# Two-layer graph network: x1 of layer 0 two groups further behind its transposes, shift and y in the next iteration, run sums added three groups behind

## The chip, the cores and the metric

The kernel runs on one core of one Trainium2 chip. The metric is the device time of one execution in microseconds. Engines are named as in the profile: PE is TensorE (PEld its weight load), DVE is VectorE, ACT is ScalarE, POOL is GpSimd, SP is SyncE. A number such as L957 is a line of the kernel before.

## The reference

Input are 12,500 nodes of 128 features, 200,000 edges sorted by their target node, and 50 features for each edge. Two layers follow each other.

```python
h = relu(layernorm(x))
agg = segment_sum(h[src], dst, 12500)          # layer 0
x = x + agg @ W_rel.T + b_rel + h @ W_root.T

h = relu(layernorm(x))                         # layer 1
ew = silu(edge_attr @ We1 + be1) @ We2 + be2
agg = segment_sum(h[src] * ew, dst, 12500)
x = x + h + silu(agg @ Wn1 + bn1) @ Wn2 + bn2
```

## The kernel before, in words

**Tiles.** An edge tile is 128 edges, a block four tiles, a group (`g`) three blocks, so 12 tiles; the sixth and last group of an iteration has two blocks. The edges are cut into 23 iterations (`it`) of six groups. The nodes are cut into groups of 512 for the node update, one for each iteration from the second on, of nodes whose edges are all summed by then.

**Layer 0, edges.** POOL gathers the rows `h[src]` of an iteration with 68 indirect DMAs (L354), 12 a group; a group's rows are overwritten when DVE has picked the group of the iteration before. Because the edges are sorted, a tile's edges mostly belong to few target nodes. DVE's `run_sums(g)` does three pairs of instructions for each group: L894 multiplies all rows of a group by a mask of one of three runs, L900 sums over the tiles into a `run_sum` buffer. TensorE's `run_sums(i, g)` (L405) multiplies the three sums with one-hot matrices into one of three PSUM banks `run_seg` (they appear in the trace as ew_a, ew_b and seg). DVE's `add_runs` (L907) adds a bank to a window of `agg`, LAG = 2 groups after it summed that group's rows. `masks` (L874) and `one_hots` (L883) prepare the masks.

**Layer 0, nodes.** The steps of one node update lie between the groups of an iteration, on four engines. ACT copies `h` and, when all of the former iteration's adds are done, `agg` into feature-major buffers (L584, L586). TensorE's `product` (L424, L425) stands before its group 2. ACT adds the bias (L591). TensorE's `turned_back` (L430), the four transposes, stands before its group 3. DVE's `x1` (L957, with the statistics L937 and L941) adds the result to x behind its group 3, `node_shift` (L946, L948) stands behind group 4, `y` (L963) behind group 5. Between them ACT takes a square root (L572) and applies the relu (L578), and it stores both results (L596, L600) and waits for the stores.

**Queues.** The order on each engine is written out by hand, and each engine runs its program in that order. SP loads the next x when y has read the old one (`node_x`, L297), and behind that in the same queue the indices of the next iteration (`next_idx`, L251), whose first half must have landed before POOL begins that iteration's gather.

```python
return {2: product, 3: turned_back}                          # TensorE, before group
return {3: x1, 4: lambda: node_shift(n, r), 5: y}            # DVE, behind group
```

**Layer 1** follows when layer 0 is done, at some 2440 us, and lasts to the end.

Of the kernel before, what the change touches and what calls it, by code (L numbers as in the profile page):

```python
# [11 lines left out]
P = 128  # L12
# [5 lines left out]
TB = 4  # L18
# [3 lines left out]
ITERS = N_BLOCKS // U  # L22
assert ITERS * U == N_BLOCKS
GROUPS = -(-N_NODES // BLOCK)
# [7 lines left out]
MAX_RUNS = GB * TB  # L32
LAG = 2
SUM_BUFS = 3
G = -(-U // GB)
# [10 lines left out]
def build(nc, x, src_cols, dst_cols, dst_blocks, ef_blocks, w_rel_t, w_root_t, b_rel, we1, be1, we2, be2,  # L46
# [12 lines left out]
    with ExitStack() as ctx:  # L59
# [67 lines left out]
        def work_sets(k):  # L127
# [8 lines left out]
        run_sum = [run_slots[:, R * G:R * G + R, :], run_slots[:, R * (G + 1):R * (G + 1) + R, :],  # L136
                   hidden[:, 0, 0:R * P].rearrange("p (r f) -> p r f", f=P)]
        assert R * (G + 2) == 2 * GB * TB and G == 2 * HALF_G and LAG < SUM_BUFS

# [75 lines left out]
        def hold(eng, s, value):  # L215

            eng.wait_ge(s, value)
            eng.nop(nofuse=True)
# [160 lines left out]
        def _(pe):  # L379
# [21 lines left out]

            def run_sums(i, g):
                pe.wait_ge(s_sum[R - 1], i * G + (G + g + 2))
                for r in range(R):
                    mm = pe.matmul(run_seg[g % 3][:, 0:P], run_sum[g % SUM_BUFS][:, r, :], run_hot[g][:, r, :],  # L405
                                   start=(r == 0), stop=(r == R - 1))
                mm.then_inc(s_seg[0], 1)
# [12 lines left out]
            def node_update0(n, r):  # L420
# [6 lines left out]
                def turned_back():  # L427
# [3 lines left out]
                    tr.then_inc(s_no, 1)  # L431
                return {2: product, 3: turned_back}

            with pe.Fori(0, passes0) as p:
                for g in range(G):
                    run_sums(p * ITERS, g)
                with pe.Fori(1, ITERS) as it:
                    i = p * ITERS + it
                    steps = node_update0(p * (ITERS - 1) + it - 1, 0)
                    for g in range(G):  # L440
                        if g in steps:
                            steps[g]()
                        run_sums(i, g)
            hold(pe, s_acc[0], passes0 * N_SUMS + 1)
            with pe.Fori(0, n_late) as j:
# [79 lines left out]
        def _(act):  # L525
# [81 lines left out]
            with act.Fori(0, passes0) as p:  # L607
                edge_std(p * U, 0)
                for u in range(U):
                    edge_relu(p * U, u)  # L610
                    if u + 1 < U:
                        edge_std(p * U, u + 1)
                with act.Fori(1, ITERS) as it:
                    n = p * (ITERS - 1) + it - 1
                    side_by_side([node_update0(loop_group(it), n, 0, (p * ITERS + it) * G + 1, n + 1)])
            hold(act, s_acc[0], passes0 * N_SUMS + 1)
            with act.Fori(0, n_late) as j:
                n = passes0 * (ITERS - 1) + j * LATE
                side_by_side([node_update0(g, n + r, r, passes0 * N_SUMS + 1, n + LATE)
                              for r, g in enumerate(late_groups(j))])  # L620
# [63 lines left out]
        def _(dve):  # L684
# [6 lines left out]
            dve.reg_mov(done, G)  # L691
            dve.sem_inc(s_acc[0], 1)
            dve.sem_inc(s_acc[1], 1)
# [193 lines left out]
            def run_sums(g):  # L887
# [4 lines left out]
                for r in range(R):  # L892
# [6 lines left out]
                    dve.wait_ge(s_pick[r], done)  # L899
                    v.tensor_reduce(run_sum[g % SUM_BUFS][:, r, :], picked[:, 0:tiles, :].rearrange("p e f -> p f e"),  # L900
                                    AX.X, ALU.add).then_inc(s_sum[r], 1)
# [49 lines left out]
            def node_update0(n, r, loaded):  # L951
# [12 lines left out]
                return {3: x1, 4: lambda: node_shift(n, r), 5: y}  # L964

            v.memset(dst_rel[:, N_BLOCKS:N_BLOCKS + GB, :], 0.0)
            v.memset(run_dst[:, N_SUMS:N_SUMS + HALF_G, :], 0.0)
            hold(dve, s_hh, GROUPS)
            for r in range(H_SETS):
                hold(dve, s_hcopy[r], GROUPS // H_SETS + 1)  # L970
            with dve.Fori(0, passes0) as p:
                masks(0)
# [5 lines left out]
                for u in range(U):  # L978
# [5 lines left out]
                    if u == blocks_of(g)[-1]:  # L984
# [4 lines left out]
                        if g >= LAG:  # L989
                            add_runs(g - LAG, window_base(0, g - LAG), done)  # L990
                    if u == blocks_of(HALF_G + 1)[-1]:
                        one_hots(1, 0)
                with dve.Fori(1, ITERS) as it:
                    i = p * ITERS + it
                    n = p * (ITERS - 1) + it - 1
                    masks(it)
                    window_at = window_bases(it * G - LAG, G)
                    landed_full = dve.snap(landed(i, 0))
                    landed_last = dve.snap(landed(i, G - 1))
                    steps = node_update0(n, 0, n + 1)  # L1000
                    for g in range(G):
                        if g == 0:
                            hold(dve, s_mask, i + 1)
                        dve.wait_ge(s_rows[0][g], landed_full if g < G - 1 else landed_last)
                        run_sums(g)
                        add_runs((g + G - LAG) % G, window_at[g], done)
                        if g == LAG - 1:
                            one_hots(it, 1)
                        if g == HALF_G + 1:
                            one_hots(it + 1, 0)  # L1010
                        if g in steps:
                            steps[g]()
                for g in range(G - LAG, G):
                    hold(dve, s_acc[0], (p + 1) * N_SUMS - G + (g + 1))
                    add_runs(g, window_base(ITERS - 1, g), (p + 1) * N_SUMS + (g + LAG + 1))
                dve.wait_ge(s_acc[0], p * N_SUMS + (N_SUMS + 1))
                next_turn(p * (2 * R + 7) + (2 * R + 2))
# [99 lines left out]
```

## Time and profile before

| | us |
|---|---|
| three runs, median (lowest to highest) | 4847.97 (4835.51 to 4857.97) |
| the profiled execution | 4856.87 |
| its span, first to last instruction | 4855.1 |
| DVE busy in the span | 2218.9 |
| POOL busy in the span | 2975.1 |
| PE busy in the span | 2172.8 |

The profile is of one execution. A timeline line gives the start, the duration, the engine, the line of the kernel and the operation, and in brackets how long the engine had been idle and what released it. "remote" stands where no instruction of the profile ended at the moment of release. Ends of matmuls are modelled.

### The profile page before, as it was taken

To read this page: it belongs to the slowest core of one execution; us is meant where nothing else is said; L and a number is where in the kernel's file an instruction comes from. 1 tells how busy PE (TensorE), PEld (TensorE's weight loads), DVE (VectorE), ACT (ScalarE), POOL (GpSimd) and SP (SyncE) were. 2 spreads that over 40 slices of the span, in tenths; PEclk is the share of its full clock that TensorE was granted. 3 is DMA by queue.
4 is the path that set the end of the run, shared out by engine and by line. 5 is a ranking of instruction groups with operands and counts; after the bars stand their busy time and mean duration, and the time that the engine had idled before them with its cause. 6 is when DMAs were issued, how large, how long until landed. Compare 5 with 4: busy or idle time off the path is not lost.

```text
span 4855.1 us, 29421 instructions
## 1 busy us (share of the span) xinstructions
PE 2172.8 (45%) x7600; PEld 1276.3 (26%) x7600; DVE 2218.9 (46%) x2541; ACT 739.2 (15%) x1263; POOL 2975.1 (61%) x3135
## 2 busy tenths in 40 slices
PE   1111111111111111111237777777777777777778
PEld 0110010100101001010114444444444444444444
DVE  5876665865757658575822222222222222222222
ACT  2400000000000000000012222222222222222222
POOL 6375755757557566575265666666666666666663
PEclk9965555555555555555557777777778787777878
DMA  4221211212112122121122222222222222222222
GB/s 119 76 60 46 59 47 49 64 46 58 51 50 59 46 55 57 47 59 46 37 64 63 62 69 68 66 64 64 64 72 65 65 67 64 71 65 65 67 65 61
DMA packets 230576, 296.55 MB, mean 61 GB/s; under 512 B 68963, under 2 KB 160277, under 8 KB 230432
## 3 DMA queue, kind: packets, MB, share of 16 engines
q0 software_dynamic: 100096, 205.20, 16.3%
q10 hardware_dynamic: 61378, 60.59, 4.5%
q1 hardware_dynamic: 69086, 30.60, 2.3%
q14 instruction: 12, 0.10, 0.0%
q8 instruction: 4, 0.07, 0.0%
HBM read 269.68 MB, written 26.48 MB: 61 GB/s over the span
## 4 chain that ended last, share of the span: by engine, by line
another core or an unknown queue 32%; DVE 31%; PE 22%; issue 11%; ACT 2%; DVEq 1%; POOL 0%; DMA 0%; ACTq 0%; SPq 0%; POOLq 0%
DVE wide L894 14%; DVE onehot L900 8%; PE wide L459 6%; PE wide L454 6%; PE seg L415 5%; DVE hidden L900 3%; PE ew_b L465 2%; PE ew_a L465 2%; DVE onehot L883 1%; DVE onehot L865 1%; DVEq L911 1%; DVE agg L907 0%; DVE n_stats L937 0%; ACT hidden L647 0%
## 5 line engine op out<-in xcount | busy, mean ns | idle before, releaser
L354 POOL DMA_INDIRECT rows<-h_rows,idx x3060 | 2901.7, 948 | 1792.7 <-issue 1001.5
L415 PE MATMUL seg<-onehot,rows 128*128 128x128 f32 x3128 | 535.6, 327 | 373.6 <-DVE agg L924 278.4
L894 DVE TENSOR_TENSOR wide<-rows,consts_ps 128x1536 f32<-128x1536 f32 (+1 forms) x414 | 691.5, 1670 | 18.4 <-issue 6.3
L1033 DVE TENSOR_TENSOR rows<-ew_a,rows 128x512 f32<-128x512 f32 x207 | 142.8, 690 | 1107.5 <-remote 589.7
L459 PE MATMUL wide<-hidden,we_sb 128*128 128x512 f32 x784 | 551.4, 792 | 198.6 <-ACT hidden L647 170.5
L415 PEld LDWEIGHTS seg<-onehot,rows 128*128 128x128 f32 x3128 | 489.8, 238 | 410.8 <-DVE agg L924 304.2
L647 ACT ACTIVATE hidden<-wide,be_col 128x512 f32<-128x512 f32 x393 | 270.0, 687 | 1559.8 <-remote 950.3
L900 DVE TENSOR_REDUCE onehot<-wide 128x128 f32<-128x1536 f32 x276 | 484.9, 1757 | 9.6
L405 PE MATMUL ew_a<-onehot 128*128 128x128 f32 x276 | 75.9, 448 | 862.6 <-DVE onehot L900 753.9
L1033 DVE TENSOR_TENSOR rows<-ew_b,rows 128x512 f32<-128x512 f32 x184 | 126.7, 688 | 559.2 <-PE ew_b L465 212.6
L652 ACT ACTIVATE agg<-wide,be_col 128x512 f32<-128x512 f32 x392 | 268.3, 684 | 290.2 <-PE wide L459 142.1
L405 PEld LDWEIGHTS ew_a<-onehot 128*128 128x128 f32 x276 | 62.3, 326 | 876.2 <-DVE onehot L900 764.5
L454 PE MATMUL wide<-ef_a,we_sb 50*128 50x512 f32 x418 | 276.7, 747 | 27.0 <-DMA ef_a<-ef_blocks 24.8
L459 PEld LDWEIGHTS wide<-hidden,we_sb 128*128 128x128 f32 x784 | 142.6, 228 | 540.8 <-issue 329.4
L454 PE MATMUL wide<-node_work,we_sb 50*128 50x512 f32 x368 | 264.9, 807 | 0.0
L957 DVE TENSOR_TENSOR xs<-node,xs 128x512 f32<-128x512 f32 x23 | 15.9, 691 | 489.1 <-remote 446.3
L405 PE MATMUL seg<-onehot 128*128 128x128 f32 x276 | 74.2, 442 | 369.1 <-issue 320.9
L405 PE MATMUL ew_b<-onehot,hidden 128*128 128x128 f32 x276 | 75.9, 448 | 356.2 <-DVE hidden L900 190.5
L865 DVE TENSOR_TENSOR onehot<-consts_ps,dst_rel 128x1536 f32<-128x1536 f32 x139 | 230.6, 1659 | 0.2 <-DVE base_row L1025 0.2
L900 DVE TENSOR_REDUCE hidden<-wide 128x128 f32<-128x1536 f32 (+1 forms) x138 | 205.7, 1490 | 4.8
L465 PEld LDWEIGHTS ew_a<-ident,agg 128*128 128x128 f32 x828 | 129.4, 172 | 164.0 <-issue 153.8
L405 PEld LDWEIGHTS ew_b<-onehot,hidden 128*128 128x128 f32 x276 | 62.3, 326 | 393.7 <-DVE hidden L900 205.8
(167 smaller groups left out, 1596.3 us busy)
## 6 DMA issues: line engine op xcount, KB each, us to landing
rows<-h_rows,idx POOLq DMA_INDIRECT x3060
ef_a<-ef_blocks ACTq DMA_DIRECT2D x70, 300.0 KB
node_work<-ef_blocks ACTq DMA_DIRECT2D x47, 300.0 KB
xs<-x SPq DMA_DIRECT2D x40, 256.0 KB
ys<-y_rows SPq DMA_DIRECT2D x26, 256.0 KB
out<-xs ACTq DMA_DIRECT2D x26, 256.0 KB
y_rows<-ys ACTq DMA_DIRECT2D x25, 256.0 KB
h_rows<-node_work ACTq DMA_DIRECT2D x23, 256.0 KB
```

Source lines behind the costliest of these rows:

```text
L354: pool.indirect_dma_start(out=rows[:, u, t, :], out_offset=None, in_=table, in_offset=bass.IndirectOffsetOnAxis(ap=idx[:, j:j + 1], axis=0 ...
L405: mm = pe.matmul(run_seg[g % 3][:, 0:P], run_sum[g % SUM_BUFS][:, r, :], run_hot[g][:, r, :], start=(r == 0), stop=(r == R - 1))
L415: mm = pe.matmul(seg_ps[:, 0:P], rows[:, u, t, :], onehot[:, g % 2, k * TB + t, :], start=(k == 0 and t == 0), stop=(last and t == TB - 1))
L454: pe.matmul(hid_ps[u % 3][:, :], we1_sb[:, :], ef[g % 2][:, k, :], start=True, stop=True).then_inc(s_hid, 1)
L459: pe.matmul(hid_ps[u % 3][:, :], we2_sb[:, :], hidden[:, u % 2, :], start=True, stop=True).then_inc(s_ew_t, 1)
L465: tr = pe.transpose(ew_ps[u % 2][:, t * P:(t + 1) * P], weights[:, u % 2, t * P:(t + 1) * P], ident[:, :])
L647: nc.scalar.activation(hidden[:, u % 2, :], hid_ps[u % 3][:, :], ACT.Silu, bias=be1_col[:, :]).then_inc(s_silu, 1)
L652: nc.scalar.activation(weights[:, u % 2, :], hid_ps[u % 3][:, :], ACT.Identity, bias=be2_col[:, :]).then_inc(s_weights, 1)
L865: return v.tensor_tensor(onehot[:, g % 2, 0:tiles, :], iota_ps.unsqueeze(1).to_broadcast([P, tiles, P]), dst_rel[:, bass.ds(it * U + g * G ...
L894: v.tensor_tensor(picked[:, 0:tiles, :], rows[:, first:first + tiles // TB, :, :].rearrange("p k t f -> p (k t) f"), run_mask[:, r, first ...
L900: v.tensor_reduce(run_sum[g % SUM_BUFS][:, r, :], picked[:, 0:tiles, :].rearrange("p e f -> p f e"), AX.X, ALU.add).then_inc(s_sum[r], 1)
L1033: v.tensor_tensor(rows[:, u, :, :], ew, rows[:, u, :, :], ALU.mult).then_inc(s_msg, 1)
```

## The change

TensorE's product goes from before group 2 to before group 3, and its transposes from before group 3 to before group 4. DVE's x1 goes from behind group 3 to behind group 5, the shift from behind group 4 to behind group 0 of the next iteration, and y from behind group 5 to behind group 1 of the next iteration; the last shift and y stand behind the loop (`node_rest`). For that the first iteration of DVE's loop is written out. DVE adds a group's sums three groups behind instead of two, the sums have six buffers of their own instead of three, and since there are still three PSUM banks, TensorE waits before each group until DVE has added the group three before. The thresholds of the waits on the adds follow. DVE also waits once, before layer 0, for the stores of `h`.

```diff
--- before.py
+++ after.py
@@ -30,8 +30,7 @@
 GB = 3
 R = 3
 MAX_RUNS = GB * TB
-LAG = 2
-SUM_BUFS = 3
+LAG = 3
 G = -(-U // GB)
 N_SUMS = ITERS * G
 assert G % 2 == 0 and HALF % GB == 0 and U == (G - 1) * GB + 2
@@ -134,8 +133,8 @@
         ef = [sb("ef_a", [D_EDGE, GB, BLOCK])[:, :, :], node_work[0:D_EDGE, :, :]]
         hidden = sb("hidden", [P, 2, BLOCK])
         run_sum = [run_slots[:, R * G:R * G + R, :], run_slots[:, R * (G + 1):R * (G + 1) + R, :],
-                   hidden[:, 0, 0:R * P].rearrange("p (r f) -> p r f", f=P)]
-        assert R * (G + 2) == 2 * GB * TB and G == 2 * HALF_G and LAG < SUM_BUFS
+                   xs[:, 1, 0:R, :], xs[:, 2, 0:R, :], ys[:, 1, 0:R, :], ys[:, 2, 0:R, :]]
+        assert len(run_sum) == G == 2 * HALF_G and R * (G + 2) == 2 * GB * TB and LAG <= HALF_G
 
         consts_ps = bank("consts_ps")
         iota_ps = consts_ps[:, 0:P]
@@ -400,9 +399,10 @@
             pe.wait_ge(s_wts, 16 * N_WTS)
 
             def run_sums(i, g):
+                pe.wait_ge(s_acc[0], i * G + (g + 1))
                 pe.wait_ge(s_sum[R - 1], i * G + (G + g + 2))
                 for r in range(R):
-                    mm = pe.matmul(run_seg[g % 3][:, 0:P], run_sum[g % SUM_BUFS][:, r, :], run_hot[g][:, r, :],
+                    mm = pe.matmul(run_seg[g % 3][:, 0:P], run_sum[g][:, r, :], run_hot[g][:, r, :],
                                    start=(r == 0), stop=(r == R - 1))
                 mm.then_inc(s_seg[0], 1)
 
@@ -429,7 +429,7 @@
                     for t in range(TB):
                         tr = pe.transpose(node_o[r][:, t * D:(t + 1) * D], aggT[r][:, t * P:(t + 1) * P], ident[:, :])
                     tr.then_inc(s_no, 1)
-                return {2: product, 3: turned_back}
+                return {3: product, 4: turned_back}
 
             with pe.Fori(0, passes0) as p:
                 for g in range(G):
@@ -441,7 +441,7 @@
                         if g in steps:
                             steps[g]()
                         run_sums(i, g)
-            hold(pe, s_acc[0], passes0 * N_SUMS + 1)
+            hold(pe, s_acc[0], passes0 * N_SUMS + LAG)
             with pe.Fori(0, n_late) as j:
                 side_by_side([node_update0(passes0 * (ITERS - 1) + j * LATE + r, r) for r in range(LATE)])
 
@@ -612,11 +612,11 @@
                         edge_std(p * U, u + 1)
                 with act.Fori(1, ITERS) as it:
                     n = p * (ITERS - 1) + it - 1
-                    side_by_side([node_update0(loop_group(it), n, 0, (p * ITERS + it) * G + 1, n + 1)])
-            hold(act, s_acc[0], passes0 * N_SUMS + 1)
+                    side_by_side([node_update0(loop_group(it), n, 0, (p * ITERS + it) * G + LAG, n + 1)])
+            hold(act, s_acc[0], passes0 * N_SUMS + LAG)
             with act.Fori(0, n_late) as j:
                 n = passes0 * (ITERS - 1) + j * LATE
-                side_by_side([node_update0(g, n + r, r, passes0 * N_SUMS + 1, n + LATE)
+                side_by_side([node_update0(g, n + r, r, passes0 * N_SUMS + LAG, n + LATE)
                               for r, g in enumerate(late_groups(j))])
 
             def node_update1(g, n, r, issued):
@@ -689,7 +689,7 @@
             dve.sem_inc(s_seg[0], G + LAG)
             done = dve.alloc_register("sums_done")
             dve.reg_mov(done, G)
-            dve.sem_inc(s_acc[0], 1)
+            dve.sem_inc(s_acc[0], LAG)
             dve.sem_inc(s_acc[1], 1)
             dve.sem_inc(s_ny, 1)
             dve.sem_inc(s_mout, 1)
@@ -897,7 +897,7 @@
                                     .to_broadcast([P, tiles, P]),
                                     ALU.mult).then_inc(s_pick[r], 1)
                     dve.wait_ge(s_pick[r], done)
-                    v.tensor_reduce(run_sum[g % SUM_BUFS][:, r, :], picked[:, 0:tiles, :].rearrange("p e f -> p f e"),
+                    v.tensor_reduce(run_sum[g][:, r, :], picked[:, 0:tiles, :].rearrange("p e f -> p f e"),
                                     AX.X, ALU.add).then_inc(s_sum[r], 1)
 
             def add_runs(g, base, value):
@@ -963,11 +963,45 @@
                     v.tensor_tensor(ys[:, r, :, :], xs[:, r, :, :], h1s[r], ALU.add).then_inc(s_ny, 1)
                 return {3: x1, 4: lambda: node_shift(n, r), 5: y}
 
+            def node_rest(n):
+
+                steps = node_update0(n, 0, n + 1)
+                steps[4]()
+                steps[5]()
+
+            def edges0(p, it, first):
+
+                i = p * ITERS + it
+                n = p * (ITERS - 1) + it - 1
+                masks(it)
+                window_at = window_bases(it * G - LAG, G)
+                landed_full = dve.snap(landed(i, 0))
+                landed_last = dve.snap(landed(i, G - 1))
+                steps, earlier = node_update0(n, 0, n + 1), node_update0(n - 1, 0, n)
+                for g in range(G):
+                    if g == 0:
+                        hold(dve, s_mask, i + 1)
+                    dve.wait_ge(s_rows[0][g], landed_full if g < G - 1 else landed_last)
+                    run_sums(g)
+                    add_runs((g + G - LAG) % G, window_at[g], done)
+                    if g == LAG - 1:
+                        one_hots(it, 1)
+                    if g == HALF_G + LAG - 1:
+                        one_hots(it + 1, 0)
+                    if g == 0 and not first:
+                        earlier[4]()
+                    if g == 1 and not first:
+                        earlier[5]()
+                    if g == G - 1:
+                        steps[3]()
+
             v.memset(dst_rel[:, N_BLOCKS:N_BLOCKS + GB, :], 0.0)
             v.memset(run_dst[:, N_SUMS:N_SUMS + HALF_G, :], 0.0)
             hold(dve, s_hh, GROUPS)
             for r in range(H_SETS):
                 hold(dve, s_hcopy[r], GROUPS // H_SETS + 1)
+            for r in range(H_SETS):
+                hold(dve, s_hstore[r], 16 * (GROUPS // H_SETS + 1))
             with dve.Fori(0, passes0) as p:
                 masks(0)
                 one_hots(0, 0)
@@ -988,32 +1022,16 @@
                         run_sums(g)
                         if g >= LAG:
                             add_runs(g - LAG, window_base(0, g - LAG), done)
-                    if u == blocks_of(HALF_G + 1)[-1]:
+                    if u == blocks_of(HALF_G + LAG - 1)[-1]:
                         one_hots(1, 0)
-                with dve.Fori(1, ITERS) as it:
-                    i = p * ITERS + it
-                    n = p * (ITERS - 1) + it - 1
-                    masks(it)
-                    window_at = window_bases(it * G - LAG, G)
-                    landed_full = dve.snap(landed(i, 0))
-                    landed_last = dve.snap(landed(i, G - 1))
-                    steps = node_update0(n, 0, n + 1)
-                    for g in range(G):
-                        if g == 0:
-                            hold(dve, s_mask, i + 1)
-                        dve.wait_ge(s_rows[0][g], landed_full if g < G - 1 else landed_last)
-                        run_sums(g)
-                        add_runs((g + G - LAG) % G, window_at[g], done)
-                        if g == LAG - 1:
-                            one_hots(it, 1)
-                        if g == HALF_G + 1:
-                            one_hots(it + 1, 0)
-                        if g in steps:
-                            steps[g]()
+                edges0(p, 1, True)
+                with dve.Fori(2, ITERS) as it:
+                    edges0(p, it, False)
+                node_rest((p + 1) * (ITERS - 1) - 1)
                 for g in range(G - LAG, G):
-                    hold(dve, s_acc[0], (p + 1) * N_SUMS - G + (g + 1))
+                    hold(dve, s_acc[0], (p + 1) * N_SUMS - G + (g + LAG))
                     add_runs(g, window_base(ITERS - 1, g), (p + 1) * N_SUMS + (g + LAG + 1))
-                dve.wait_ge(s_acc[0], p * N_SUMS + (N_SUMS + 1))
+                dve.wait_ge(s_acc[0], p * N_SUMS + (N_SUMS + LAG))
                 next_turn(p * (2 * R + 7) + (2 * R + 2))
             with dve.Fori(0, n_late) as j:
                 n = passes0 * (ITERS - 1) + j * LATE
```

## Rows read from the trace of the kernel before

**Rows 1.** Waits, 300 to 2500 us: total us, times, longest us.
```profile
DVE xs L957 <- remote: 446.3, 18, 34.0
...
ACT node_work L591 <- remote: 288.6, 10, 42.3
...
DVE agg L907 <- remote: 125.0, 34, 5.2
```

**Rows 2.** Windows of two iterations: sum us, then PE, PEld, DVE, ACT, POOL busy.
```profile
1510.62:1627.52 116.90, 14.42 (x44) 10.05 (x44) 66.92 (x58) 3.89 (x8) 74.73 (x79) 0.50 0.20 52
1627.52:1710.54 83.02, 14.16 (x44) 9.97 (x44) 66.55 (x58) 3.89 (x8) 53.96 (x58) 0.52 0.21 54
```

**Rows 3.** Timeline of POOL: start us, us, instruction, idle before it.
```profile
1549.52 0.94 POOL L354 DMA_INDIRECT rows<-h_rows,idx  x1 [0.30 <-issue]
...
1608.18 0.94 POOL L354 DMA_INDIRECT rows<-h_rows,idx  x1 [0.30 <-issue]
1639.20 0.94 POOL L354 DMA_INDIRECT rows<-h_rows,idx  x1 [30.08 <-DVE wide L894]
```

**Rows 4.** Timeline of DVE, long iteration.
```profile
1546.32 0.29 DVE L907 TENSOR_TENSOR agg<-ew_a,agg 128x128 f32 x1 [1.60 <-remote]
...
1562.42 0.29 DVE L907 TENSOR_TENSOR agg<-ew_b,agg 128x128 f32 x1 [5.17 <-remote]
...
1594.62 0.29 DVE L907 TENSOR_TENSOR agg<-ew_a,agg 128x128 f32 x1 [5.17 <-issue]
```

**Rows 5.** Timeline of PE over the pair.
```profile
1557.30 1.65 PE L405 MATMUL ew_a<-onehot 128*128 128x128 f32 x6 [10.88 <-issue]
...
1565.37 1.91 PE L425 MATMUL node<-node_work,w_rel_sb 128*128 128x512 f32 x2
...
1606.46 1.11 PE L430 MATMUL node<-ident,node_work 128*128 128x128 f32 x4 [30.15 <-ACT node_work L591]
...
1673.95 1.91 PE L424 MATMUL node<-hT,w_root_sb 128*128 128x512 f32 x2
1675.65 1.91 PE L425 MATMUL node<-node_work,w_rel_sb 128*128 128x512 f32 x2
```

**Rows 6.** Timeline of ACT over the pair.
```profile
1536.70 0.63 ACT L584 ACTIVATE hT<-agg 128x512 f32 x1 [9.96 <-DMA y_rows<-ys]
...
1605.72 0.69 ACT L591 ACTIVATE node_work<-node,b_rel_col 128x512 f32<-128x512 f32 x1 [42.27 <-remote]
...
1642.00 1.65 ACT L578 ACTIVATE node_work<-xs,n_shift,n_rstd 128x128 f32<-128x128 f32 x4 [12.07 <-DVE n_shift L948]
...
1683.14 0.69 ACT L591 ACTIVATE node_work<-node,b_rel_col 128x512 f32<-128x512 f32 x1 [9.75 <-issue]
```

**Rows 7.** Timeline of DVE, short iteration.
```profile
1627.52 0.69 DVE L957 TENSOR_TENSOR xs<-node,xs 128x512 f32<-128x512 f32 x1 [32.61 <-remote]
...
1641.61 0.17 DVE L946 RECIPROCAL n_rstd<-n_std 128x4 f32<-128x4 f32 x1
...
1649.64 0.68 DVE L963 TENSOR_TENSOR ys<-xs,node_work 128x512 f32<-128x512 f32 x1
...
1661.53 0.28 DVE L907 TENSOR_TENSOR agg<-ew_a,agg 128x128 f32 x1
...
1672.37 0.28 DVE L907 TENSOR_TENSOR agg<-ew_b,agg 128x128 f32 x1
...
1710.54 0.69 DVE L957 TENSOR_TENSOR xs<-node,xs 128x512 f32<-128x512 f32 x1 [14.95 <-issue]
```

**Rows 8.** Timeline of SP's DMA issues.
```profile
1533.69 1.27 SPq L297 DMA_DIRECT2D xs<-x  x1
1544.07 9.11 SPq L251 DMA_DIRECT2D idx<-src_cols  x2
```

**Rows 9.** Source line L218: ns min/median/max.
```profile
L218 PEldq EVENT_SEMAPHORE  x451: 51/51/51, 148.9 to 4844.2; - x151
...
L218 SPq EVENT_SEMAPHORE  x355: 3/17/1394, 56.7 to 4825.2; - x178
```

## The prediction

> **What bounds the kernel now.** I read the waits first, then the windows of one pair of iterations, then its timelines engine by engine. Layer 1 is not touched by the diff, so only layer 0 counts. In the waits the reader sees who stands idle there [rows 1]: DVE 446.3 us before x1 (L957) and 125.0 before the adds (L907), both put down to "remote", that is to nothing with a drawn end beside it; ACT 288.6 before L591, in ten waits.
>
> Two neighbouring iterations are not alike: from x1 to x1 they take 116.90 and 83.02 us with the same DVE work, 66.92 and 66.55 [rows 2]. The pair is 199.92, an iteration 99.96 on the mean, and 22 of them make 2199 us. No engine is full. Three things could set the pace: DVE (67 an iteration), the gather on POOL (68 issues an iteration; the 48 from 1549.52 to 1608.18 come every 1.248, so 85 us) [rows 3], or TensorE.
>
> TensorE's arithmetic is short, but its results come late. Four adds of the long iteration start 16.10 apart each time, from 1546.32 to 1594.62, and DVE waits up to 5.17 for them [rows 4]. The last of them adds the sums of bank ew_a, which were drawn at 1557.30, 37 us earlier [rows 5]. The product is drawn to 1567.28, and ACT's L591, which waits for it, starts at 1605.72, 38 us later, after 42.27 idle [rows 5, 6]. The transposes end at 1607.57 as drawn, and x1 starts at 1627.52, after 32.61 idle [rows 5, 7]. So a group of run sums costs 16.10 in this state and not the 1.65 drawn.
>
> When is it prompt? Behind a pause of the gather. The gather issues up to 1608.18 and resumes at 1639.20, after 30.08 in which it waited for DVE's picks [rows 3], for DVE itself stood before x1. From that x1 on the adds come without a wait, at 1661.53 and 1672.37, 10.84 apart, which is DVE's own time for a group [rows 7]. The product is drawn at 1673.95 right behind, but L591 only starts at 1683.14, 5.6 us behind the product's drawn end of 1677.56 [rows 5, 6], and the next x1 at 1710.54 has waited 14.95 [rows 7]. TensorE was thus prompt for some 35 us of renewed gathering (1639.20 to 1673.95), and late after that until the next pause. That the gather causes it is read from the coincidence; why, no row shows.
>
> In the late state six groups and one node update go through TensorE in an iteration. From the product at 1673.95 to the x1 at 1627.52 + 199.92 = 1827.44 are 153.5 us, with seven groups (112.7) and two products and transposes, so 40.8, or 20.4 a node update. A late iteration is therefore 6 x 16.10 + 20.4 = 117.0, the 116.90 of the window [rows 2].
>
> **The change, part by part.**
> *x1 to g5, product to g3, transposes to g4.* DVE does two more groups before it asks for x1, but the product also goes in one group later, and TensorE serves in order: between product and transposes lies one group, before and after. So where TensorE is late, x1 to x1 is still 117.0. What is won is cover in the prompt state, where the x1 of the second iteration waited 14.95. The 117.0 goes by when readers started, L591 after 42.27 idle [rows 6]. The Trainium skill, Perfetto Trace Analysis, section "Tensor Engine Instruction (MATMUL, LD_WEIGHTS)", says that TensorE's end is estimated from the instruction's size and that the semaphore update comes behind it; the trace agrees, with those 42.27. Summed by drawn ends instead, with 1.65 for 16.10, both kernels would run at the gather's 85 and the move would be worth nothing.
> *Shift to g0 and y to g1 of the next iteration.* DVE's work is the same (y 0.68, the shift two operations of about 0.17) [rows 7]. But SP loads the next x behind y, and the next indices behind that on the same queue: x at 1533.69, indices at 1544.07, 10.4 later [rows 8], and the next iteration's gather starts at 1549.52 [rows 3], 15.8 behind the x load. After the change y ends behind x1 with its statistics (2.0), two groups (21.7), the shift (0.4) and itself (0.7): 24.8 us behind the start of x1. Ten more for the indices make a gather that resumes some 34 us behind x1, against 1639.20 - 1627.52 = 11.7 now. That is a new gate: where it binds, the gather stands 34 us. ACT's relu and two stores move along, and its copies L584 and L586 are queued behind the stores: L584 now comes 3.0 us behind y (1533.69 to 1536.70) [rows 6, 8], so at about x1 + 28, and the last add, for which L586 waits, comes at g2, x1 + 35. It is covered by 7 us.
> *Adds three groups behind, six sum buffers.* DVE gets one more group, 10.84, of slack before it needs a sum. The waits of up to 5.17 at the adds go to x1; they don't go away, since the pace there is TensorE's. One more add behind the loop, 0.28. The buffers lie in slices that the loop doesn't use otherwise: 0.
> *TensorE's new wait on the adds.* Group g's sums now wait for the add of g-3, which DVE does right behind the picks of g: 0.28 where nothing is late. Queued behind it are the product and the transposes, for which ACT and x1 wait. As an instruction it costs between 0.051 (the waits of the weight queue) and 1.394 (the longest of SP) [rows 9] a group. I take next to nothing: all adds are 16.10 apart, though between two of these groups TensorE also ran its loop's end.
> *DVE's hold for the h stores and the first iteration unrolled:* once each, behind stores that the first pass has covered for its whole length: 0. *The last shift and y alone behind the loop*, with ACT's relu of 1.65 [rows 6] between them: some 4 us, once.
>
> **The sum.** After a pause the gather resumes at x1 + 34, and if TensorE then stays prompt for 35 us as before, it does so until x1 + 69. That is one whole iteration: 67 of DVE's work and 3 of gaps, 70. Its product goes in some 35 us behind x1, so its x1 doesn't wait. Then TensorE falls behind. The second iteration has to bring five groups and one node update through, 5 x 16.10 + 20.4 = 100.9, the third takes 117.0; together 287.9. The gather over the same three: 3 x 85 + 34 = 289. It ends just there, pauses, and the cycle starts anew. At 288.5 for three an iteration is 96.2 against 99.96: -3.8 x 22 = -84, and with the 4 behind the loop -80. If the pattern stayed at two iterations, with the same 153.5 of late work, the free part would shrink from 46.4 (1627.52 to 1673.95) to 37.5: x1 2.0, y and masks 1.1, three groups 32.5, shift 0.4, add and copy to the product 1.6 (1672.37 to 1673.95). -8.9 a pair, -98, and with the 4 -94. I take -84, nearer the first. The profiled execution took 4856.87, so 4773; it lies 8.9 above 4847.97, the median of the runs shown, so 4764 by that measure, 4765 rounded.
>
> **The rivals.**
> *Slower, by the gate of y.* If TensorE falls late one group earlier after the pause than I take it, the second iteration holds six late groups and the cycle is 304, 101.3 each: +30 and 4. If it falls late so early that each pair needs a pause, the pair holds two gathers and the gate, 170 + 34 = 204 against 199.92: +4.1 x 11 = +45 and 4. From 4848 that gives 4882 to 4897. It decides from a prompt stretch under about 20 us behind the gather's return. For it: y is two groups later, with the index load behind it on SP [rows 8]. Against it: the 35 us of the trace [rows 3, 5]. 0.20.
> *No change.* The new wait lengthens every late group. At 1.394 the eleven of a cycle cost 15.3, the cycle is 303 and the result +29; at 0.7 it is -27; around 1.0 nothing is left, 4848. Against it: the 16.10 that a loop's end doesn't lengthen [rows 4]. 0.20.
> *Far faster.* TensorE stays prompt longer behind the longer pause. Four iterations with one pause are 4 x 85 + 34 = 374, 93.5 each: -142 and 4, 4710. With no wait left the gather would rule at 85: -330, 4522. Against it: 117 is above 85, so a late TensorE can't keep the gather's pace. 0.10.
>
> **How the numbers follow.** The forecast has 0.50: 4765, with a range of its own of 4715 to 4815, half a group (8 us) more or less in each cycle of three. The slower rival lies at 4882 to 4897, the far one's nearer form at 4710; the range that leaves two in ten out is 4695 to 4888. About 0.5%, 24 us, is what a measurement of this kernel tells from no change. Faster holds the forecast and the far rival: 0.60; same is the second rival, 0.20; slower the first, 0.20.
>
> **What would show it.** Right: x1 to x1 in a pattern of about 70, 100 and 117 where 83 and 117 stood, 96 on the mean; nearly no idle before the adds, and more than two thirds of the 446 left before x1; pauses of the gather near 34 us, ended by SP's index load and no longer by DVE's picks; late adds still 16.1 apart. Wrong: late adds 17 or more apart (the added wait); a pause in each pair and 204 from x1 to x1 (the gate); results that come late while the gather stands; a layer 1 that takes another time.

## The result, and the profile after

The changed kernel takes 4787.38 us (median of 7 runs, 4752.23 to 4817.72), the kernel before beside it 4857.97 (7 runs, 4835.51 to 4867.04): a ratio of 0.9854, 95% interval 0.9820 to 0.9887, so 71 us or 1.5% faster. The forecast was 4765, 83 below the median it started from. The profiled execution of the changed kernel is its fastest, 4752.23, with a span of 4750.4 against 4855.1.

Of these 104.7 us, layer 1 has 1.3 (from the last x1 to the end, 2427.5 against 2428.8). From the first x1 of the loop to the last it is 2295.99 - 329.99 = 1966.0 against 2383.91 - 313.75 = 2070.2, so -104.2 in the 21 steps between them. The first x1 comes 16.2 later, two groups behind its old place, and the stretch between the loop's last x1 and the first x1 of the node updates that follow the loop is 15.5 shorter (23.0 for 38.5): these two cancel, but for 0.7 us. In the first 20 steps an iteration takes 94.75 on the mean, 99.83 before.

Windows of the changed kernel, from x1 to x1 over three iterations (sum, then PE, PEld, DVE, ACT and POOL busy, granted clock, DMA share, GB/s), where a pair stood before [rows 2]:

```profile
1193.98:1263.57 69.59, 12.99 (x43) 9.68 (x44) 66.50 (x58) 3.89 (x8) 31.55 (x33) 0.52 0.16 41
1263.57:1354.56 90.99, 14.63 (x47) 10.28 (x46) 66.58 (x58) 3.89 (x8) 68.75 (x74) 0.50 0.24 62
1354.56:1477.76 123.20, 13.03 (x44) 9.90 (x44) 66.88 (x57) 3.89 (x8) 93.83 (x97) 0.53 0.22 58
```

DVE's work is the same 66.5 to 66.9 in each; the three differ by what DVE waits. The pattern of 69.6, 91 to 100 and 123 runs through the whole of layer 0. DVE's timeline shows where the waits lie now (x1 is still L957, the adds L907):

```profile
1193.98 0.69 DVE L957 TENSOR_TENSOR xs<-node,xs 128x512 f32<-128x512 f32 x1 [38.34 <-issue]
1208.96 0.28 DVE L907 TENSOR_TENSOR agg<-seg,agg 128x128 f32 x1
1220.10 0.28 DVE L907 TENSOR_TENSOR agg<-ew_a,agg 128x128 f32 x1
1220.30 0.68 DVE L963 TENSOR_TENSOR ys<-xs,node_work 128x512 f32<-128x512 f32 x1
...
1263.57 0.68 DVE L957 TENSOR_TENSOR xs<-node,xs 128x512 f32<-128x512 f32 x1
...
1354.56 0.69 DVE L957 TENSOR_TENSOR xs<-node,xs 128x512 f32<-128x512 f32 x1 [21.34 <-remote]
...
1406.37 0.29 DVE L907 TENSOR_TENSOR agg<-seg,agg 128x128 f32 x1 [2.06 <-remote]
1422.47 0.29 DVE L907 TENSOR_TENSOR agg<-ew_a,agg 128x128 f32 x1 [5.17 <-remote]
1439.27 0.29 DVE L907 TENSOR_TENSOR agg<-ew_b,agg 128x128 f32 x1 [9.06 <-issue]
1477.76 0.69 DVE L957 TENSOR_TENSOR xs<-node,xs 128x512 f32<-128x512 f32 x1 [36.94 <-issue]
```

The x1 of the first iteration (1263.57) doesn't wait at all, the second waits 21, the third 37 and 16 at the adds; before, both of a pair waited [rows 7]. The late adds are 16.10 apart, as before [rows 4], and 16.80 once. ACT's L591 and TensorE's timeline show from where on TensorE is late: the product is drawn to 1306.58, its reader starts at 1327.87.

```profile
1301.53 1.65 PE L405 MATMUL ew_b<-onehot,xs 128*128 128x128 f32 x6 [9.79 <-DVE agg L907]
...
1304.67 1.91 PE L425 MATMUL node<-node_work,w_rel_sb 128*128 128x512 f32 x2
```

```profile
1327.87 0.69 ACT L591 ACTIVATE node_work<-node,b_rel_col 128x512 f32<-128x512 f32 x1 [25.73 <-issue]
```

In the steady cycle the gather now pauses once in three iterations, and SP's index load ends the pause, where DVE's picks ended it [rows 3]. Timelines of POOL and of SP:

```profile
1199.78 1.10 POOL L353 DMA_INDIRECT rows<-h_rows,idx  x1 [0.30 <-issue]
1229.47 0.95 POOL L353 DMA_INDIRECT rows<-h_rows,idx  x1 [28.60 <-DMA idx<-src_cols]
```

```profile
1221.25 1.29 SPq L296 DMA_DIRECT2D xs<-x  x1
1226.82 1.09 SPq L250 DMA_DIRECT2D idx<-src_cols  x2
```

The x load follows y (1220.30), the indices the x load, the gather the indices: 35.5 us behind x1. The waits from 300 to 2500 us (total, times, longest):

```profile
DVE xs L957 <- issue: 211.9, 6, 38.3
DVE xs L957 <- remote: 205.6, 8, 37.6
POOL rows L353 <- DMA idx<-src_cols: 140.1, 5, 28.7
...
DVE agg L907 <- remote: 71.4, 13, 9.1
...
DVE agg L907 <- issue: 27.1, 7, 9.1
```

The kernel before has two lines more than [rows 1] shows:

```profile
DVE xs L957 <- issue: 42.2, 3, 15.0
...
DVE agg L907 <- issue: 38.9, 8, 5.2
```

So before x1 417.5 us are left of 488.5, and before the adds 98.5 of 163.9.

### The profile page after: what moved, and what is told of

The parts are those of the page before. It is cut to its first block, busy times and chain, and to the rows that moved or that the text cites. A ratio compares the mean times of both kernels' runs of the same rounds, so it can differ in the third digit from the quotient of the medians.

```text
span 4750.4 us, 29563 instructions
## 1 busy us (share of the span) xinstructions
PE 2158.6 (45%) x7600; PEld 1272.9 (27%) x7600; DVE 2216.7 (47%) x2541; ACT 739.0 (16%) x1263; POOL 2999.1 (63%) x3135
## 3 DMA queue, kind: packets, MB, share of 16 engines
q0 software_dynamic: 100096, 205.20, 16.7%
## 4 chain that ended last, share of the span: by engine, by line
DVE 31%; another core or an unknown queue 24%; PE 24%; issue 16%; ACT 2%; DVEq 2%; POOL 0%; DMA 0%; ACTq 0%; SPq 0%; POOLq 0%
DVE wide L894 14%; PE wide L459 7%; PE wide L454 6%; PE seg L415 6%; DVE xs L900 4%; DVE onehot L900 3%; DVE ys L900 3%; PE ew_b L465 2%; PE ew_a L465 2%; DVE onehot L883 1%; DVEq L911 1%; DVE onehot L865 1%; DVE agg L907 1%; PE node L473 1%
## 5 line engine op out<-in xcount | busy, mean ns | idle before, releaser
L405 PE MATMUL seg<-onehot 128*128 128x128 f32 x138 | 37.8, 447 | 667.3 <-DVE agg L907 477.4
L900 DVE TENSOR_REDUCE xs<-wide 128x128 f32<-128x1536 f32 x138 | 242.5, 1757 | 4.8
L900 DVE TENSOR_REDUCE onehot<-wide 128x128 f32<-128x1536 f32 x138 | 242.5, 1757 | 4.8
L405 PEld LDWEIGHTS seg<-onehot 128*128 128x128 f32 x138 | 31.2, 326 | 673.9 <-issue 344.5
L957 DVE TENSOR_TENSOR xs<-node,xs 128x512 f32<-128x512 f32 x23 | 15.8, 688 | 418.2 <-issue 211.9
L900 DVE TENSOR_REDUCE ys<-wide 128x128 f32<-128x1536 f32 (+1 forms) x138 | 205.7, 1491 | 4.8
L430 PE MATMUL node<-ident,node_work 128*128 128x128 f32 x92 | 24.7, 423 | 380.5 <-ACT node_work L591 275.9
L465 PE MATMUL ew_a<-ident,agg 128*128 128x128 f32 x828 | 156.5, 322 | 4.4 <-issue 4.4
```

What stands on the lines that cost most here:

```text
L405: mm = pe.matmul(run_seg[g % 3][:, 0:P], run_sum[g][:, r, :], run_hot[g][:, r, :], start=(r == 0), stop=(r == R - 1))
L465: tr = pe.transpose(ew_ps[u % 2][:, t * P:(t + 1) * P], weights[:, u % 2, t * P:(t + 1) * P], ident[:, :])
L900: v.tensor_reduce(run_sum[g][:, r, :], picked[:, 0:tiles, :].rearrange("p e f -> p f e"), AX.X, ALU.add).then_inc(s_sum[r], 1)
```

## Experiments

The sets of runs were made on different chips, where the kernel before takes from 4830 to 4901 us. So the ratios to the kernel before in the same set are what is compared.

**One part alone: x1, shift and y.** The changed kernel with

```diff
-LAG = 3
+LAG = 2
...
-                pe.wait_ge(s_acc[0], i * G + (g + 1))
...
-                return {3: product, 4: turned_back}
+                return {2: product, 3: turned_back}
```

> The change with the adds left two groups behind (and so without TensorE's new wait, the product before group 2 and the transposes before group 3): only x1, the shift and y move. Theory (TensorE late while the gather runs, prompt for some 35 us behind a pause; the move of x1 and y gives the cycle of three iterations): cycle of three again, about 75, 97 and 119 from x1 to x1, 97 on the mean, some 50 to 70 us faster than before, with the waits moved from x1 to the adds. Rival (the third group of lag is what gains): no faster than before, 83 and 117 in turn.

Measured: 4742.50 against 4829.63, a ratio of 0.9808 (0.9769 to 0.9848). From x1 to x1 76.9, 88.5 and 123.2. The waits, 300 to 2500 us:

```profile
DVE agg L906 <- remote: 363.2, 43, 19.0
POOL rows L353 <- DMA idx<-src_cols: 194.6, 7, 29.7
DVE agg L906 <- issue: 146.2, 18, 18.3
```

The theory held; the gain, 87 us, is more than it said. x1 itself has no wait left; the waits stand before the adds. The longest, 18 to 19, stand before the add right ahead of x1 (timeline of DVE):

```profile
1194.61 0.29 DVE L906 TENSOR_TENSOR agg<-seg,agg 128x128 f32 x1 [19.01 <-remote]
1194.82 0.68 DVE L956 TENSOR_TENSOR xs<-node,xs 128x512 f32<-128x512 f32 x1
```

This add, two groups behind group 5, takes the sums of group 3, which TensorE serves right behind the transposes. So it waits for the node update in x1's place.

**The other part alone: the lag.** x1, shift and y stay behind groups 3, 4 and 5:

```diff
-                    if g == 0 and not first:
-                        earlier[4]()
-                    if g == 1 and not first:
-                        earlier[5]()
-                    if g == G - 1:
-                        steps[3]()
+                    if g in steps:
+                        steps[g]()
```

(and without `earlier` and without the shift and y behind the loop)

> The change with x1, shift and y left behind groups 3, 4 and 5 of their own iteration: only the adds, the buffers, TensorE's wait, the product and the transposes move. Theory: the product now goes in one group later and x1 asks for it no later, so x1 stands in every iteration: 100 to 109 us each, 0 to 200 us slower than before (nearest 4990), and no idle before the adds. Rival (the lag alone pays, since it takes the 125 us of waits at the adds away): some 50 to 100 us faster than before.

Measured: 4798.60 against 4829.63, 0.9930 (0.9908 to 0.9952): faster by 31 us, where the theory said no change or slower. It was right about the place of the wait and wrong about its sum. The waits and two x1:

```profile
DVE xs L957 <- remote: 561.6, 19, 30.9
...
POOL rows L353 <- DVE wide L894: 272.3, 21, 15.4
```

```profile
1207.36 0.69 DVE L957 TENSOR_TENSOR xs<-node,xs 128x512 f32<-128x512 f32 x1 [29.68 <-remote]
1305.11 0.69 DVE L957 TENSOR_TENSOR xs<-node,xs 128x512 f32<-128x512 f32 x1 [29.68 <-remote]
```

x1 stands 29.7 in every iteration and no add waits; an iteration is 97.0 to 97.8, and the gather waits 13 in each (272.3 in 21). So a pause of 13 in every iteration is enough for the adds to find TensorE prompt, where I had counted on a long pause; only x1 still finds it late, 24.8 behind the transposes' drawn end (1280.29).

**The gate of y taken away.** SP loads the first half of the next indices ahead of the next x:

```diff
                 load_idx(it + 1, 0, HALF, s_idx_a)
+                if between is not None:
+                    between()
...
-                    node_x([loop_group(it)], p * (ITERS - 1) + it - 1)
-                    next_idx(0, p * ITERS + it, it)
+                    next_idx(0, p * ITERS + it, it, lambda: node_x([loop_group(it)], p * (ITERS - 1) + it - 1))
```

> The changed kernel, but SP loads the first half of the next indices ahead of the next x, so that the gather's return no longer waits for y. Theory (a long pause is what makes TensorE prompt): the pauses get shorter or split (10 to 32 us), about 99 us an iteration, so 20 to 60 us slower than the changed kernel. Rival (the pause is lost time of the gather, 28 us in three iterations): the changed kernel's 96 less up to 9 an iteration, up to 200 us faster than it.

Measured: 4780.67 against 4829.63, 0.9891 (0.9852 to 0.9931). The gather's pauses are back with DVE's picks and near 21 us, mostly in pairs of iterations (69.6 and 120.8), as the timeline of POOL shows:

```profile
1240.39 0.94 POOL L354 DMA_INDIRECT rows<-h_rows,idx  x1 [20.62 <-DVE wide L895]
...
1431.04 0.94 POOL L354 DMA_INDIRECT rows<-h_rows,idx  x1 [20.84 <-DVE wide L895]
```

The rival, up to 200 us faster than the changed kernel, fell. The theory had the pauses right and the size too large: 97.4 an iteration in place of 99, and 13 us slower than the changed kernel of the same set (0.9864, below) in place of 20 to 60. The intervals of the two overlap.

**The changed kernel again,** twice, without an edit.

> The changed kernel once more, for a second trace of it. If the cycle of three is stable, the trace shows 70, 94 and 123 again and the time varies in layer 1 or by some iterations; if the times of its executions (4752 to 4818) come from the pattern, a slower execution shows a stretch of two-iteration cycles.

> The changed kernel, timed beside the one in which only x1, the shift and y move: a ratio of about 0.986 to the kernel before, and 69.6, 94 and 123 from x1 to x1.

Measured: 0.9864 (0.9824 to 0.9904) and 0.9853 (0.9837 to 0.9869). The cycle of three is there in both. In the first it is broken once, by a pair of 73.8 and 122.5. In the second the middle iteration takes 102.9 in place of 91 to 100 from the eighth step on, and the gather pauses twice a cycle (32.8 and 8.3). DVE's x1 there:

```profile
1503.37 0.69 DVE L957 TENSOR_TENSOR xs<-node,xs 128x512 f32<-128x512 f32 x1 [37.64 <-remote]
...
1572.95 0.68 DVE L957 TENSOR_TENSOR xs<-node,xs 128x512 f32<-128x512 f32 x1
...
1675.93 0.69 DVE L957 TENSOR_TENSOR xs<-node,xs 128x512 f32<-128x512 f32 x1 [33.31 <-remote]
```

The middle iterations of the profiled execution in the first section are 95.4 on the mean; 103 in all seven cycles would be 53 us more, most of the spread of the changed kernel's times in its first set (65 us). That this is the cause of the spread is not shown.

The kernel with x1, shift and y alone, without a further edit:

> The kernel in which only x1, the shift and y move, once more, timed beside the whole change. If the third group of lag is worth nothing (both run in cycles of three of 288 us), its ratio to the kernel before lies within 0.5% of the changed kernel's; if the lag, the buffers or TensorE's wait cost something, it stays some 0.5% below.

Measured, beside the second of these: 0.9832 (0.9816 to 0.9848), 4816.24 against 4826.42 for the whole change. In both sets the part alone is a little faster than the whole. The intervals of the ratios overlap, but in this set each of the five times of the part (4807 to 4821) lies below each of the four of the whole (4822 to 4830). So the third group of lag gains nothing here, and may cost some 0.2%; which of its parts would cost that is open.

**Fewer and more instructions on TensorE.** Sums and one-hots in bfloat16:

```diff
-        run_hot = [run_slots[:, R * g:R * g + R, :] for g in range(G)]
...
+        slots16 = run_slots.rearrange("p s c -> p (s c)").bitcast(BF16).rearrange("p (s c) -> p s c", c=P)
+        run_hot = [slots16[:, R * g:R * g + R, :] for g in range(G)]
...
+        run_sum = [slots16[:, R * (G + g):R * (G + g) + R, :] for g in range(G)]
```

> The changed kernel with the run sums and their one-hot matrices in bfloat16, so that each of the three products of a group is one weight load and one matmul in place of two and two (6 in place of 12 a group); the sums are rounded to bfloat16, nothing else is left out. Theory (a late TensorE hands over at 16.10 / 12 = 1.34 us an instruction): a late group costs 8.05, less than DVE's 10.84, a late iteration 6 x 8.05 + 20.4 = 69; no wait before x1 is left and the gather rules at 85: about 11 an iteration, 200 to 260 us faster than the changed kernel. Rival (what is late is the hand-over, whatever is handed over): 96 an iteration as before, within 30 us of it.

Measured: 4751.48 against 4901.30, 0.9693 (0.9670 to 0.9716). The waits for TensorE are gone, from the adds and from x1; DVE waits for rows:

```profile
DVE wide L895 <- DMA rows<-h_rows,idx: 461.1, 90, 6.1
```

The window of one iteration, 95.1 us:

```profile
1302.51:1397.60 95.09, 7.63 (x26) 3.32 (x26) 66.92 (x58) 3.89 (x8) 72.98 (x68) 0.52 0.21 56
```

The gather rules, as the theory said, and it never pauses; but its 68 issues take 95 us and not 85. Two of them in its timeline are 2.10 and 2.09 behind the one before, and many are 1.40:

```profile
1339.40 1.79 POOL L354 DMA_INDIRECT rows<-h_rows,idx  x1 [0.30 <-issue]
1341.49 1.80 POOL L354 DMA_INDIRECT rows<-h_rows,idx  x1 [0.30 <-issue]
1343.59 1.10 POOL L354 DMA_INDIRECT rows<-h_rows,idx  x1 [0.30 <-issue]
```

So the gain beyond the change is some 79 us (0.9693 against 0.9854, of 4901), a third of what was expected.

The first product of each group done twice:

```diff
+                pe.matmul(run_seg[g % 3][:, 0:P], run_sum[g][:, 0, :], run_hot[g][:, 0, :], start=True, stop=True)
                 for r in range(R):
```

> The changed kernel with the first product of each group done twice (the second starts the bank anew): 16 instructions a group on TensorE. Theory: late adds 16 x 1.34 = 21.5 apart, 70 and some 130 from x1 to x1 or slower, 130 to 180 us slower than the changed kernel. Rival (lateness by hand-over): adds still 16.1 apart and no more than 20 us slower.

Measured, one run: 5027.58, with 4901.30 for the kernel before and so some 4830 for the changed kernel (4901 x 0.9854). 69.6 and 140.8 in turn, and the adds:

```profile
1533.86 0.29 DVE L908 TENSOR_TENSOR agg<-seg,agg 128x128 f32 x1 [3.60 <-remote]
1554.86 0.29 DVE L908 TENSOR_TENSOR agg<-ew_a,agg 128x128 f32 x1 [10.07 <-remote]
...
1577.29 0.29 DVE L908 TENSOR_TENSOR agg<-ew_b,agg 128x128 f32 x1 [14.69 <-remote]
...
1620.69 0.69 DVE L958 TENSOR_TENSOR xs<-node,xs 128x512 f32<-128x512 f32 x1 [41.84 <-remote]
```

The late adds are 21.00 and 22.43 apart, where 16.10 and 16.80 stood: four instructions more cost 4.9 and 5.6, 1.23 and 1.41 each. A late TensorE is late by instructions. The time is some 198 us above the changed kernel, more than the 130 to 180 expected: the gather now pauses 41 us in every pair of iterations, and a pair is 210.4, about 2 x 85 + 41.

**Less of the gather.** Half the rows in each:

```diff
-                                out=rows[:, u, t, :], out_offset=None, in_=table,
-                                in_offset=bass.IndirectOffsetOnAxis(ap=idx[:, j:j + 1], axis=0),
+                                out=rows[0:n, u, t, :], out_offset=None, in_=table,
+                                in_offset=bass.IndirectOffsetOnAxis(ap=idx[0:n, j:j + 1], axis=0),
...
-                    gather(0, h_rows, i, i)
+                    gather(0, h_rows, i, i, P // 2)
```

> The changed kernel with gathers of 64 rows in place of 128 from the second iteration on (the other half of each tile keeps the first iteration's rows, so that part of the sums is left out); the number of gathers is the same. Theory A (the gather's traffic makes TensorE late): late adds come 8 to 12 us apart in place of 16.1, and the waits before x1 fall by more than half. Theory B (the number of gathers that are issued does it): late adds 16.1 apart as long as gathers are issued every 1.248; if the issue gets shorter, the gather stands longer and TensorE is late less often, about 86 to 95 an iteration.

Measured, one run: 4860.26, with 4901.30 for the kernel before and so some 4830 for the changed kernel. The adds and the gather's issues:

```profile
1456.76 0.29 DVE L907 TENSOR_TENSOR agg<-seg,agg 128x128 f32 x1 [2.15 <-issue]
1472.89 0.29 DVE L907 TENSOR_TENSOR agg<-ew_a,agg 128x128 f32 x1 [5.20 <-remote]
```

```profile
1443.60 0.90 POOL L353 DMA_INDIRECT rows<-h_rows,idx  x1 [0.30 <-issue]
1444.80 0.89 POOL L353 DMA_INDIRECT rows<-h_rows,idx  x1 [0.30 <-issue]
```

Half the traffic, and the late adds are still 16.13 apart, and the waits before x1 are not shorter (488.4 in all, 417.5 in the changed kernel): theory A fell. An issue comes every 1.20 where it came every 1.25 [rows 3], so there is almost nothing in the number of rows. Of theory B the time is wrong: 69.6, 106.4 and 123.3, a mean of 99.8, not 86 to 95. The gather's pauses are longer (35.8, and 16.7 more in each cycle), but TensorE is not late less often for it.

Half the gathers:

```diff
-                        for t in range(TB):
+                        for t in range(0, TB, every):
...
-                    gather(0, h_rows, i, i)
+                    gather(0, h_rows, i, i, 2)
```

(with the waits for landed rows lowered to the number that comes)

> The changed kernel with every second gather left out from the second iteration on (34 in place of 68 an iteration; the rows of the others stay those of the first iteration, so part of the sums is left out). Theory (gathers being issued make TensorE late): with half of them TensorE is prompt most of the time, waits before x1 are gone, and DVE's 67 to 72 us rule an iteration: some 500 us faster than the changed kernel. Rival (TensorE is late by itself when its results are asked for this often): late adds 16.1 apart again and iterations above 85.

Measured, one run: 4266.81, with 4897.08 for the kernel before and 4826.42 for the changed kernel. Each of 20 iterations is 69.6 to 69.9 long, no x1 and no add waits:

```profile
1291.47 0.68 DVE L962 TENSOR_TENSOR xs<-node,xs 128x512 f32<-128x512 f32 x1
...
1361.06 0.68 DVE L962 TENSOR_TENSOR xs<-node,xs 128x512 f32<-128x512 f32 x1
```

```profile
1323.15 0.94 POOL L358 DMA_INDIRECT rows<-h_rows,idx  x1 [27.46 <-DMA idx<-src_cols]
```

That is 560 us below the changed kernel, where some 500 were expected. TensorE does the same instructions as in the changed kernel, and none of them is late. The gather runs some 42 us of each 69.6 here and waits 27. So this run doesn't tell fewer gathers from a pause in every iteration: 42 us behind a pause TensorE was prompt in the changed kernel too.

**A TensorE that doesn't set the pace, without the whole change.** The edit of the bfloat16 sums, on the kernel in which only x1, shift and y move, and on the kernel before.

> Run sums and one-hots in bfloat16 (the sums are rounded, nothing else is left out) on the kernel in which only x1, the shift and y move. Theory: TensorE no longer sets the pace, the gather does at its 95 us, so the lag is worth nothing here either: a ratio of 0.967 to 0.972 as with the whole change, no pauses of the gather in the steady part, no wait before x1. Rival (the third group of lag pays once the long waits are gone): slower than that by 0.5% or more.

> The kernel before, with run sums and one-hots in bfloat16 (the sums are rounded, nothing else is left out). Theory (the change pays only by covering what a late TensorE costs): with 6 instructions a group TensorE no longer sets the pace, the gather does at about 95 us an iteration whether x1 is moved or not, so a ratio of 0.967 to 0.973, as with the change. Rival (x1 needs the distance to its transposes in any case): waits before x1 stay, 97 to 100 us an iteration and a ratio of 0.985 or more.

Measured: 0.9691 (0.9674 to 0.9708) for the first, 0.9677 (0.9647 to 0.9708) for the second, 4705.87 against 4861.90. With bfloat16 sums the ratio is the same, within the intervals, whether x1 is moved or not. The kernel before with them waits, like the others, for rows:

```profile
DVE wide L895 <- DMA rows<-h_rows,idx: 469.6, 87, 7.7
```

These kernels beat both, at the price of run sums rounded to bfloat16.

## Why the prediction was right, and where it was off

**TensorE hands over late while the gather is issued: shown.** Half the gathers end it, half the rows in each don't, and instructions more or fewer on TensorE lengthen or end the waits. The prediction took 16.10 a group and had no price for an instruction. The late iteration of 123.20 gives one: it holds 88 of them (x44 and x44 in its window), 1.40 each. The dearer groups have the same price, 16.80 / 12 and 22.43 / 16; a group of 16.10 has 1.34. The Trainium skill, Perfetto Trace Analysis, section "Tensor Engine Instruction (MATMUL, LD_WEIGHTS)", has TensorE's drawn ends as estimates. These runs agree, for by drawn ends the extra product adds some 0.4 us (1495.92 to 1498.00, 2.08 for 1.65) to a group that took 4.9 longer.

**The cycle of three: right, with its parts off on both sides.** The sum took 70, 100.9 and 117.0, 287.9; the window shows 69.6, 91.0 and 123.2, 283.8, and the repetitions have cycles up to 296. In the second iteration the step that TensorE falls late 35 us behind the gather's return was off: reckoned back from x1, it was late from the sums of 1301.53 on, 72 us behind the return at 1229.47. From there two groups and a node update, 2 x 16.10 + 20.4 = 52.6, end at 1354.1; x1 came at 1354.56. In the third the late iteration was sized at 117.0 and took 6.2 more: three groups and 3.5 to the add at 1406.37, 0.7 at the add of 1439.27, and 38.5 from there to x1, so 22.4 for the node update where 20.4 was taken. 22.4 is 1.40 for each of its 16 instructions. The two misses, 9.9 too much and 6.2 too little, nearly cancel, so that the sum came within 4.1 is in part luck.

**The gate of y: right.** 34 us were worked out, the gather came back 35.5 behind x1, and SP's index load is what it waits for. The parts were off here too: y ended 27.0 behind x1 where 24.8 was taken, and from there it was 8.5 where ten were. The pause itself is 28.6 and not 34, since the gather's last issue before it comes 5.8 behind x1 (1199.78); so the gather's own sum is 3 x 85 + 28.6 = 283.6, as the window has it, and not 289. The gate does not decide: without it the gather pauses for DVE, 21 us in place of 28, but more often.

**The adds and the lag: right** that the lag does not take the waits away; x1 moved alone gives the same cycle and as much time. But "nearly no idle before the adds" failed: 98.5 of 163.9 us stayed there. The 446 of which more than two thirds should stay before x1 was the "remote" line alone; of the 488.5 with "issue", 417.5 stayed. **The wait added on TensorE: right**, as far as the groups show, that it costs next to nothing, for most late groups take 16.10 as before. No run has the lag of three without this wait, so its price alone is not shown.

**The size.** -84 was forecast from an iteration of 96.2, and the profiled execution, the fastest of its seven, has 94.75 and -104.7; the median of the seven has -71. In the second repetition, whose ratio is that of the median, an iteration takes 96.8. Its cycle of 295.8 lies halfway between the forecast's 288 and the 304 of the rival in which TensorE falls late one group earlier; its middle iteration of 103 is nearer the forecast's 100.9 than the rival's 117.

**What stays open** is how issued gathers make TensorE's instructions late, and why a pause undoes it for 35 us in one kernel and 72 in another. Half the traffic changes neither the price nor the pattern's form, so it is not the bytes. The Trainium skill, NOTIFIC — the notification-queue block, section 7.1, "Overflow: three behaviours, one of which stalls the engine", says that the internal pipeline of the block that takes the engines' records holds its producers back rather than lose a record. No run here shows whether that is at work, nor what the kernels would take unrecorded.

## What to carry to other kernels

When an engine's results come late against their drawn ends, measure the price of its work from one reader's start to the next (here 16.10 a group) and add the stretch up from that. Moving a reader later then only shifts the wait, unless the pause that it makes for another engine changes. Over 20 steps an iteration took 99.83 before, 94.75 with the change, 94.80 with x1 alone and 97.58 with the lag alone, each in one profiled execution: four schedules for the same two rates, 85 for the gather and about 117 to 123 for a late TensorE. In each the iteration is about the gather's 85 and its share of the pauses: 30 in two iterations before, 28.6 in three in the cycle shown, 13 in each with the lag alone. The larger gain lay in fewer instructions on the late engine, and after it the schedule no longer mattered.

## What had not been expected of the hardware

Gathers of 64 rows follow each other every 1.20 us and gathers of 128 rows every 1.25: the count of gathers is what costs. With TensorE relieved, the gather's own issues spread out to 1.40 and 2.10 in places, 95 us for 68; the changed kernel has some of these too, around the end of a long iteration. These steps are multiples of 0.70, and so is the longest of SP's semaphore instructions [rows 9], 1.394.

The late results come in the same steps: 16.10, 16.80, 21.00, 22.43 and 38.49 between the adds and x1 shown above are 23, 24, 30, 32 and 55 times 0.70, to within 0.03, and the 1.40 of a late TensorE instruction is two. That the two engines and SP share a resource is suggested by this and not shown; no view names one.
